# Taking eleven products on constants out of the stretch between attention and feed-forward

### What does this kernel compute?

```python
# attention
q = rope((x @ Wqa @ Wqb).reshape(b, s, H, D)); k, v = split(x @ Wkva @ Wkvb); k = rope(k)
w = softmax(where(causal, -inf, q k^T * D ** -0.5))
x = x0 + (w v).reshape(b, s, E) @ Wout + bout                 # x = layernorm(x0) above
# feed-forward, on h = layernorm(x)
scores = softmax(h @ gate_w.T + gate_b); top_v, top_i = top_k(scores, 2)
for e in range(8):
    gate = count(top_i == e) * top_v.sum(-1)
    inter = h @ wi.T + bi + (h @ lora_A[e].T) @ lora_B[e].T
    out += gate * (relu(inter) @ wo.T + bo)
y = x + out
```

### What was edited?

Five calls of `keep_warm` between the last values and the expansion product are taken out, with 2, 3, 1, 1 and 4 products, and with them two names for the banks that they wrote. The calls at the head of the kernel stay, and so does everything else.

```diff
-        HEAD_WARM, TAIL_WARM, ROUTER_WARM = 3, 3, 2
+        HEAD_WARM = 3
...
             weigh_values(3, "C")
 
-            keep_warm(2, TAIL_WARM)
-
             for t in range(QT):
                 pe.wait_ge(o_copied, 2 + t)
                 nc.tensor.transpose(bank(LAST_OUT_BANK[t])[:, 0:P], o_sb[:, t * P:(t + 1) * P], ident_f[:, :]).then_inc(last_out, 1)
-            keep_warm(3, TAIL_WARM)
             for t in range(QT):
                 pe.wait_ge(att_done, t + 1)
                 nc.tensor.transpose(bank(ATT_T_BANK[t])[:, 0:P], att[:, t, :, :].rearrange("p h d -> p (h d)"), ident_f[:, :])\
                   .then_inc(att_t_full, 1)
-            keep_warm(1, TAIL_WARM)
             pe.wait_ge(wout_step, 3)
...
                 nc.tensor.transpose(bank(X1_T_BANK[t])[:, 0:P], x1_centred[:, t, :], ident_f[:, :]).then_inc(x1t_full, 1)
-            keep_warm(1, ROUTER_WARM)
             for t in range(QT):
                 pe.wait_ge(x1t_done, t + 1)
                 nc.tensor.matmul(router_ps[:, t, :], x1_t[:, t * P:(t + 1) * P], la_gate_t, start=True, stop=True).then_inc(router_full, 1)
-            keep_warm(4, ROUTER_WARM)
             for t in range(QT):
                 pe.wait_ge(xn2_done, t + 1)
```

### What does the profiler show before the change?

The page is one execution under the profiler, slowest core; times in us unless marked ns, Lnnn a source line. Parts: engine busy times, 40 slices in busy tenths (PEclk is TensorE's granted clock), DMA queues, the critical chain, the costliest instruction groups (busy, mean ns, idle before and its releaser), DMA issues.

```text
span 50.2 us, 1545 instructions; the slowest of 8 cores (48.6 to 50.2 us)
## 1 busy us (share of the span) xinstructions
PE 44.0 (88%) x597; PEld 29.2 (58%) x597; DVE 32.5 (65%) x111; ACT 24.5 (49%) x54; POOL 18.6 (37%) x70
## 2 busy tenths in 40 slices
PE   3999999999695947979999999999999799999900
PEld 1335547843452833548757877784565468789800
DVE  3109730589599999998799762814096997639140
ACT  0640413047488304999968696953330614960000
POOL 3989580004983174564246643192005000000000
PEclk9999999999999999999999999999999999999999
DMA  0499896200000000000000000000000000000002
GB/s 0 89 256 155 224 286 168 45 0 0 0 0 13 0 0 0 0 0 13 13 0 0 0 13 0 0 13 0 0 0 0 0 7 0 0 13 0 0 21 84
DMA packets 1128, 1.77 MB, mean 35 GB/s; under 512 B 128, under 2 KB 992, under 8 KB 1120
## 3 DMA queue, kind: packets, MB, share of 16 engines
q1 hardware_dynamic: 720, 1.39, 11.7%
q10 hardware_dynamic: 400, 0.28, 2.1%
HBM read 1.53 MB, written 0.13 MB: 33 GB/s over the span
## 4 chain that ended last, share of the span: by engine, by line
PE 70%; DVE 22%; issue 2%; ACT 1%; DVEq 1%
PE ps L1080 17%; DVE neg_max L703 12%; PE ps L1052 11%; PE ps L1225 7%; PE ps L1018 5%; PE ps L1217 4%; PE ps L930 4%; PE ps L1232 3%; PE ps L995 2%; DVE rest_q L655 2%; PE ps L1088 2%; PE ps L1100 2%; PE ps L1026 1%; PE ps L1201 1%; PE ps L1190 1%
## 5 line engine op out<-in xcount | busy, mean ns | idle before, releaser
L1080 PE MATMUL ps<-const-bfloat16-1.0 128*128 128x512 bf16 x39 | 12.8, 455 | 0.8 <-PEq L1302 0.8
L703 DVE TENSOR_REDUCE neg_max<-ps 128x2 f32<-128x512 f32 (+3 forms) x16 | 12.2, 817 | 0.6 <-PE ps L1002 0.6
L505 ACT ACTIVATE probs<-ps 128x1024 f32<-128x1024 f32 (+1 forms) x12 | 10.2, 881 | 1.8 <-PE ps L1026 1.8
L1080 PEld LDWEIGHTS ps<-const-bfloat16-1.0 128*128 128x128 bf16 x39 | 4.1, 115 | 4.6 <-issue 2.7
L1052 PE MATMUL ps<-probs,v_aug 128*32 128x64 f32 (+2 forms) x256 | 5.9, 235 | 0.0
L930 PE MATMUL ps<-ident_b,q_parts 128*128 128x128 bf16 x32 | 4.0, 222 | 1.4 <-POOL q_parts L386 0.7
L1052 PEld LDWEIGHTS ps<-probs,v_aug 128*32 128x32 f32 x256 | 4.6, 109 | 1.0 <-issue 0.2
L995 PE MATMUL ps<-k_t,q_t 64*128 64x256 bf16 (+3 forms) x32 | 4.2, 299 | 0.6 <-ACT q_t L475 0.5
L1018 PE MATMUL ps<-q_max_t,k_t 64*128 64x128 bf16 (+1 forms) x72 | 4.2, 224 | 0.4 <-ACT q_max_t L483 0.3
L930 PEld LDWEIGHTS ps<-ident_b,q_parts 128*128 128x128 bf16 x32 | 2.0, 97 | 3.9 <-issue 2.7
L380 POOL CAST q_parts<-neg_max 128x2 bf16<-128x2 f32 (+2 forms) x9 | 1.8, 198 | 5.7 <-DVE neg_max L703 5.6
(11 more groups left out here) (151 smaller groups left out, 80.2 us busy)
## 6 DMA issues: line engine op xcount, KB each, us to landing
wbig<-w_big SPq DMA_DIRECT2D x1, 902.0 KB, 8.3
x_sb<-x SPq DMA_DIRECT2D x2, 128.0 KB, 3.2
row_sb<-rows SPq DMA_DIRECT2D x1, 132.0 KB, 8.2
tab<-tables ACTq DMA_DIRECT2D x1, 112.0 KB, 3.6
wa<-w_a ACTq DMA_DIRECT2D x1, 96.0 KB, 3.1
y<-y_sb SPq DMA_DIRECT2D x1, 64.0 KB, 1.6
y<-y_sb ACTq DMA_DIRECT2D x1, 64.0 KB, 1.6
```

The source lines that it names most:

```text
L505: nc.scalar.activation(probs[:, g, :, UNIT_PLACES[u], :], score_banks(("exp", g, u))[:, :, 0:n].rearrange("p i (s c) -> p i s c", c=P), AC ...
L703: last = nc.vector.tensor_reduce(neg_max[:, g, block, :], score_banks(("max", g, u))[:, :, at:at + (block + 1) * P], AX.X, ALU.max, negate ...
L1080: nc.tensor.matmul(bank(warm_bank)[:, 0:cols], nc.const_aps.tensor(1.0, [P, P], BF16), nc.const_aps.tensor(1.0, [P, cols], BF16), start=Tr ...
```

### How fast was the old version?

| | before |
|---|---|
| time, median of 3 (lowest to highest) | 51.94 us (51.33 to 52.02) |
| profiled execution, its time | 51.94 us |
| its span, slowest core (all cores) | 50.2 us (48.6 to 50.2) |
| PE busy | 44.0 us (88%), 597 instructions |
| DVE busy | 32.5 us (65%) |
| ACT busy | 24.5 us (49%) |
| POOL busy | 18.6 us (37%) |
| granted TensorE clock, all cores | 1.000 |
| products on constants (L1080), the whole kernel | 39, 12.8 us busy |

### Faster or slower?

The kernel now needs 2.6% more time.

| | before | after |
|---|---|---|
| time, median (lowest to highest) | 51.88 us (51.33 to 52.02, 4 runs) | 53.08 us (52.91 to 53.44, 4 runs) |
| ratio, 95% interval | | 1.0261 (1.0169 to 1.0353) |
| profiled execution, its time | 51.94 us | 52.91 us |
| its span, slowest core (all cores) | 50.2 us (48.6 to 50.2) | 51.1 us (49.1 to 51.1) |
| PE busy | 44.0 us | 43.0 us |

The kernel became slower by 2.6%, or 1.2 us; by the interval it is surely slower, but whether by more than 2% is not settled.

The account below looks back on a forecast made before the run. Values to expansion product: bound by latency, not TensorE's throughput. Delays of about 0.1 us at each place summed to 0.3 to 0.5 us saved, later durations kept: 51.5 us from 51.88 us measured before, range 51.0 to 54.2.

Parts of the forecast that it names:

- the products cost only what they hold back, and fill waits otherwise: Between values and expansion product: eleven unread products, 2.4 us in all, cost only the delay of the next real product.
- taking them out saves 0.3 to 0.5 us: From the values to the expansion product: removing the eleven products saves 0.3 to 0.5 us, summed over their places.
- some 0.1 us at each place: Delay before first transposes, normalised-output transposes, projection and last transposes: about 0.1 us each; before the router product, under 0.1.
- the four before the last transposes: Four products ending near 39.06 us were to hold only the first of two transposes, about 0.1 us of the chain.
- the clock stays up, as TensorE is busy about half of the time with no hole over 0.8 us: Before the expansion, without the eleven: TensorE busy roughly 3 of 6 us, taken as enough to hold the clock.
- the expansion and what follows keep their durations: From the expansion product onward, durations were to stay as before, with no change in size.
- a fall to 1.2 GHz that ends at about 54.2 us: Dense end partly at half speed: 2 to 3 us more less the saving; slower by over 2% had 0.32.
- the side that had got 0.32: Whole kernel: the outcome slower by over 2%, chance 0.32.

### Why was the prediction wrong?

The main cause: without the products TensorE's clock falls from 2.4 to 1.2 GHz on some cores, just as the dense feed-forward products begin. On a core where it fell (a fallen core) those products took 7.43 us from the first to the start of the last group, where a core at full clock took 5.91 us, so a fall costs 1.52 us. It came on 12 of the 32 cores of four executions, and the time is that of the slowest of eight cores: each execution had at least one, and 51.88 us became 53.08 us. With a single product put back, between the transposes of the centred sum and the router product, none of 80 cores fell and the kernel took 51.89 us against 52.01 us for the kernel before on that chip.

- **That the products cost only what they hold back, and fill waits otherwise: right as far as it goes, the clock aside.** With them gone TensorE waits instead: 0.40, 0.39 and 0.72 us ahead of three of its pairs of transposes, and everything behind is hardly earlier.
- **That taking them out saves 0.3 to 0.5 us: wrong in size.** From the last output copies to the first store a core without a fall took 14.11 us before and 14.08 us after: 0.03 us. With the first six products back it took 14.11 us, with the last five back 14.08 us, so the 0.03 us is all of the first six, and the rest of the forecast, some 0.1 us at each place, wasn't there. The estimate had taken the first of the two output copies as done after half of the pair's 0.45 us (each takes 0.27 us), and had put the rest until TensorE's start down to the products. But the transposes started 0.33 us after the copies both with the products (33.81 to 34.14) and without (33.28 to 33.61). Those of the normalised outputs did start earlier, 0.23 instead of 0.32 us after the normalisation, but their copy followed after 0.37 instead of 0.31 us (34.50 to 34.87 against 35.12 to 35.43). For the four before the last transposes the estimate took the end at 39.06 us from the rows, where ends are modelled; the transposes started at 38.91, 0.34 us after the last normalisation began, and without the four also 0.34 us after it (38.01 to 38.35). They held back nothing.
- **That the clock stays up, as TensorE is busy about half of the time with no hole over 0.8 us: wrong, and this is the step that turned the forecast.** The size of the holes was right (0.72 us the longest), and TensorE was even busier than forecast, 3.70 of 6.00 us instead of 3. But that this holds the clock rested on no row. With the eleven products the same stretches were busy for 2.80 and 2.63 us of 3.00. The sparsest 3 us of that trace before its last products were some 17 us earlier, with 1.99 us busy and a hole of 0.68 us, at a granted clock of 1.00: the nearest row there was, and one in favour of the forecast, but not as sparse as what was left. After the change it was 1.92 and then 1.78 of 3.00 us, and the clock fell to 0.50.
- **That the expansion and what follows keep their durations:** right on the cores without a fall (1.13 us for the first four records in both kernels), wrong on the fallen ones (1.69 us on the profiled core).
- **The rival, a fall to 1.2 GHz that ends at about 54.2 us: right in kind, too dear.** It had put a fall at 2 to 3 us, which less the saving gives 53.4 to 54.6 us. Measured are 1.52 us on the fallen core, since the clock was back after some 3.4 us, when the low-rank products had just begun: the twelve records that it had put at half speed kept their 2.78 us. The time rose by less, 1.2 us: a fallen core would have ended at 49.3 to 50.1 us without its fall (spans of 50.8 to 51.6 us less 1.52 us), and the slowest core before ended at up to 50.5 us. The measured 53.08 us lay inside the range of 51.0 to 54.2 us, but on the side that had got 0.32.

Two rivals of the clock's part are out. Presence of the instructions: with all eleven back, but with 32 columns instead of 512, cores still fell (12 of 40) and the ratio was 1.0178 (1.0144 to 1.0212). The longest hole: with the four products that fill it left out and the seven others in, no core of 80 fell.

That only about a third of the cores fall is mostly a matter of timing. In the profiled executions of the three kernels with falls, the clock rose at the head between 5.0 and 5.9 us on 8 of 24 cores, and 6 of them fell, about 34.1 us after the rise; none of the 16 with an earlier or later rise did. With the single product back, 3 cores rose in that range and none fell. The Trainium skill ("TensorE: Matmul & The Clock Gate", section "What's actually happening") says that the monitor runs free of the kernel, so that the moment of a change varies. The traces agree: the rise at the head came anywhere from before 4 to 6.7 us.

What stays open: why two cores in that range held their clock (rises at 5.1 and 5.3 us, beside fallen ones with the same), how much of the one product is needed (eleven of 32 columns weren't enough), and whether transposes and products of 32-bit data count like the products on constants, which no run tested. The kernel with the single product ran on a chip from which no run with a fall is on record; the six put back, which fell, and the five put back, which didn't, shared one chip.

### What carries over to other kernels?

Products that nobody reads can be worth their place even where TensorE is far from the limit, and their worth isn't in the stage where they stand but in the next dense one: look there for a granted clock of 0.5. Ahead of a dense stage, ask what the trace shows of a stretch as sparse as the one that will be left; if it shows none, nothing in it says that the clock holds, and a fall on a few cores is enough, as the slowest of eight sets the time. Once it is known that a few are needed, try the places one by one: here one product of eleven was enough, the four after it were enough as well, the six ahead were not, and all eleven together cost 0.03 us. And when a fall is missing on a core, see first whether that core would have fallen: compare cores whose clock rose at the same moment at the head.

### What did the runs show of the hardware that was not expected?

- A stretch whose longest hole between TensorE's products was 0.72 us was enough for a fall, and one product of 0.22 us in the right place was enough against it; six products ahead of the projection, 1.3 us of work, were not (11 of 32 cores fell).
- The Trainium skill ("TensorE: Matmul & The Clock Gate", section "HAM oscillation — how this bites in real kernels") tells of falls through long waits on transfers. Here the stretch had no transfer to wait for, and the fall came from a chain of small steps with short holes.
- The granted clock in the profile reads 1.00 at the head of the kernel, where nine products of 512 columns took 4.00 us (0.43 us each, against 0.22 us at 2.4 GHz later), but 0.50 in a fall in the middle. At the head the pitch of the products has to be read instead.
- A fall cost the fallen core nearly the same in each kernel that had one: 15.60 us in the stretch without the products, 15.59 or 15.60 us with the narrow ones and 15.64 us with the first six, against 14.08 to 14.11 us without a fall.
